# Two-layer graph kernel: four build chunks and two spread pieces moved into the mix stage, and another order of the head

## The edit

- Chunks 0 to 3 of the next batch and pieces 0 and 1 (tile 4) are done in the second phase of the mix, between its products. The window starts with seven pieces behind the turn of y, then groups of three chunks from chunk 4. The gate banks of chunks 0 to 3 and the waits for banks are set to fit, and ScalarE clears the column sums ahead of the window's gates.
- The spread takes tile 0 after tile 7. SyncE asks for tile 4 of the next batch before the second phase has ended, and for tiles 5, 6 and 7 between the last reloads.
- The head loads adj of batch 0 in growing squares: 512 columns of the tiles above, then the four tiles of the square, instead of whole rows.
- In the head VectorE does the additions of chunks 0 to 6 before any multiplication; U is turned and copied out in halves, by ScalarE (three) and VectorE (one); the loads of weight, bias and scale go from ScalarE's queue to SyncE's, behind adj; GpSimd clears the sums; ScalarE runs one sigmoid on a 128 x 1 tile at the start.

```diff
-BEHIND = (2, 2, 1, 2, 1, 2, 1, 2, 1, 1, 2, 1, 1, 1)
+BEHIND = (2, 2, 2, 2, 2, 1, 1, 2, 2, 1, 1, 0)
+FIRST = 4
+IN_MIX = 2
+IN_TURN = 3
+SUMS_AHEAD = 7
# mix_plan
-            ("rows", 1, [7, 8, 9, 10, 11, 15])]
+            ("rows", 1, [7]), ("piece", 0), ("rows", 1, [8]), ("piece", 1),
+            ("build", [0, 1, 2], [0, 1]),
+            ("rows", 1, [9, 10]),
+            ("build", [3], [2, 3]),
+            ("rows", 1, [11, 15])]
# chunk_groups, window_plan
-    return [[0]] + [list(range(c, c + 3)) for c in range(1, len(chunks), 3)]
+    return [list(range(c, c + 3)) for c in range(FIRST, len(chunks), 3)]
-    plan = [("piece", 0), ("piece", 1), ("turn", 0)] + [("piece", k) for k in range(2, n)]
+    plan = [("piece", IN_MIX), ("turn", 0)] + [("piece", k) for k in range(IN_MIX + 1, n)]
# the order of the spread
-    spread_order = list(range(EARLY, T)) + list(range(EARLY))
+    spread_order = list(range(EARLY, HALF)) + [0] + list(range(HALF, T)) + list(range(1, EARLY))
+    next_order = [row for row in spread_order if row >= EARLY]
# SyncE, behind the mix
+                if not last:
+                    load_next(b, t, par, 0)
                 sp.wait_ge(y_ready, PHASES * b + PHASES)
-                for row in range(HALF, T):
-                    load_again(b, par, row, HALF, CHUNK * (row // CHUNK + 1))
+                for k, row in enumerate(range(HALF, T, 2)):
+                    for near in (row, row + 1):
+                        load_again(b, par, near, HALF, CHUNK * (near // CHUNK + 1))
+                    if not last and k < IN_TURN:
+                        load_next(b, t, par, 1 + k)
# SyncE, head
-            for row in range(T):
-                load_row(0, 0, 0, row)
+            for g in range(G):
+                for row in range(CHUNK * g):
+                    sp.dma_start(rows[:, row, g * CW:(g + 1) * CW],
+                                 adj_rows[0, row][:, g * CW:(g + 1) * CW]).then_inc(square_in[g], 16)
+                for row in range(CHUNK * g, CHUNK * g + CHUNK):
+                    load_again(0, 0, row, 0, CHUNK * (g + 1))
# VectorE, around the norms of the mix
-                for phase in range(PHASES):
-                    norm0(b, par, phase)
+                norm0(b, par, 0)
+                if b < B - 1:
+                    build_first(b + 1, 1 - par)
+                norm0(b, par, 1)
# VectorE, head
-            dve.wait_ge(u_turned, 2)
-            dve.tensor_copy(by_node(u_right[:, :]), by_tile(ps_t)).then_inc(u_ready, 1)
-            dve.wait_ge(u_ready, 2)
-            build(0, 0)
+            for c in range(5):
+                add(0, 0, c)
+            dve.wait_ge(u_turned, 3)
+            dve.tensor_copy(by_node(u_right[:, :])[:, :, 0:T // 2], by_tile(ps_a, 0)).then_inc(u_ready, 1)
+            for c in range(5, SUMS_AHEAD):
+                add(0, 0, c)
+            for c in range(SUMS_AHEAD):
+                multiply(0, 0, c)
+            build(0, 0, chunk_groups(chunks)[1:])
# TensorE, head: two chunks and their gates in turn, before
-            for c in range(0, NCH, 2):
-                for k in (c, c + 1):
-                    build_chunk(0, 0, 0, k)
-                for k in (c, c + 1):
-                    gate_chunk(0, k)
+            for c in range(3):
+                build_chunk(0, 0, 0, c)
+            pe.wait_ge(left_stacked, 3)
+            turn_stack(0, ps_o)
+            for c in range(3, 5):
+                build_chunk(0, 0, 0, c)
+            pe.wait_ge(u_split, 5 + 3)
+            turn_stack(1, ps_a)
+            for c in range(5, SUMS_AHEAD):
+                build_chunk(0, 0, 0, c)
+            pe.wait_ge(u_ready, 4)
+            for c in range(SUMS_AHEAD):
+                gate_chunk(0, c)
+            for group in chunk_groups(chunks)[1:]:
+                for c in group:
+                    build_chunk(0, 0, 0, c)
+                for c in group:
+                    gate_chunk(0, c)
...
```

More of the change, by code:

```diff
@@ L33 @@
 EARLY = 4
+IN_MIX = 2
 LEAD = 8
-BEHIND = (2, 2, 1, 2, 1, 2, 1, 2, 1, 1, 2, 1, 1, 1)
+BEHIND = (2, 2, 2, 2, 2, 1, 1, 2, 2, 1, 1, 0)
 BY_ONES = 2
-CLEAR_AT = 1
+FIRST = 4
+IN_TURN = 3
+SUMS_AHEAD = 7
 KT = 8
@@ L89, in mix_plan @@
             diagonals(8),
+            ("turn_y",),
             ("rows", 1, [1]),
-            turn((3, 2), (2, 3), (3, 3)), ("turn_y",),
+            turn((3, 2), (2, 3), (3, 3)),
             ("rows", 1, [12, 2]),
@@ L99, in mix_plan @@
             turn((3, 9), (3, 10), (3, 11)),
-            ("rows", 1, [7, 8, 9, 10, 11, 15])]
+            ("rows", 1, [7]), ("piece", 0), ("rows", 1, [8]), ("piece", 1),
[3 more added lines that the diff above has]
+            ("rows", 1, [11, 15])]
 def chunk_groups(chunks):
-    return [[0]] + [list(range(c, c + 3)) for c in range(1, len(chunks), 3)]
+    return [list(range(c, c + 3)) for c in range(FIRST, len(chunks), 3)]
 def window_plan(T, chunks):
-    n = LEAD
+    n = IN_MIX + LEAD
     groups = chunk_groups(chunks)
-    plan = [("piece", 0), ("piece", 1), ("turn", 0)] + [("piece", k) for k in range(2, n)]
+    plan = [("piece", IN_MIX), ("turn", 0)] + [("piece", k) for k in range(IN_MIX + 1, n)]
     for group, behind in zip(groups, BEHIND):
@@ L203, in graph_layers @@
         zero = sb("zero", [P, 1])
+        warm = sb("warm", [P, 1])
         ps_a = pb("ps_a", [P, 2, CW])
@@ L219, in graph_layers @@
         adj_in = [sem(f"adj_in{r}") for r in range(T + EARLY)]
+        square_in = [sem(f"square_in{g}") for g in range(G)]
+        zero_set = sem("zero_set")
         x_in = [sem("x_in0"), sem("x_in1")]
@@ L267, in graph_layers, with gate_bank, by_tile @@
         turn_banks = [ps_t[:, 0, :], ps_t[:, 1, :], ps_c[:, :]]
-        gate_banks = [ps_a[:, 0, :], ps_a[:, 1, :], ps_v[:, :]]
-        def by_tile(ps):
-            return ps[:, :, :].rearrange("p b n -> p (b n)").bitcast(BF16).rearrange("q (t p) -> q p t", t=T)
+        def gate_bank(c):
+            if c < FIRST:
+                return (ps_a[:, 0, :], ps_v[:, :])[c % 2]
+            return (ps_a[:, 0, :], ps_a[:, 1, :], ps_v[:, :])[(c - FIRST) % 3]
+        def by_tile(ps, half):
+            return ps[:, half, :].bitcast(BF16).rearrange("q (t p) -> q p t", t=T // 2)
         block = ctx.enter_context(nc.Block())
@@ L290, in behind_the_mix @@
                     else:
-                        sp.wait_ge(u_ready, 2)
+                        sp.wait_ge(u_ready, 4)
                     for row in range(EARLY):
@@ L321, in load_next @@
             def load_next(b, t, par, n):
-                sp.wait_ge(row_used, T * b + n + 1)
-                load_row(b + 1, t + par, 1 - par, spread_order[n])
+                row = next_order[n]
+                sp.wait_ge(row_used, T * b + spread_order.index(row) + 1)
+                load_row(b + 1, t + par, 1 - par, row)
             def behind_the_spread(b, t, par, spread_before=True):
-                for n in range(T - EARLY):
+                for n in range(1 + IN_TURN, T - EARLY):
                     load_next(b, t, par, n)
@@ L333, in _ @@
             sp.dma_start(u_in, u.rearrange("(p t) r -> p t r", p=P)).then_inc(u_in_done, 16)
-            for row in range(T):
-                load_row(0, 0, 0, row)
+            for g in range(G):
[4 more added lines that the diff above has]
+                    load_again(0, 0, row, 0, CHUNK * (g + 1))
+            sp.wait_ge(weight_zero, 1)
+            for q in range(2):
+                half = slice(C * q, C * q + C)
+                sp.dma_start(weight2[half, half], weight).then_inc(const_in, 16)
+            sp.dma_start(bias_b[:, 0, :], bias.partition_broadcast(P)).then_inc(const_in, 16)
+            sp.dma_start(scale_b[:, :], w_scale.partition_broadcast(P)).then_inc(const_in, 16)
             sp.dma_start(xs[:, 0], x_tiles[0]).then_inc(x_in[0], 16)
@@ L353, in _ @@
             pool.memset(ident[:, :], 0.0).then_inc(ident_0, 1)
+            pool.memset(shared[:, :], 0.0).then_inc(sums_zero, 1)
             pool.wait_ge(ident_0, 1)
@@ L386, in build_chunk @@
                 bank = turn_banks[c % 3]
+                if b == 0 and j % CHUNK == 0 and j and g == 0:
+                    pe.wait_ge(square_in[j // CHUNK], 16 * j)
                 if first_of_row[j] == c:
@@ L390, in build_chunk @@
                     pe.wait_ge(sum_done, NCH * b + c - 2)
+                elif b > 0:
+                    pe.wait_ge(kt_done, NU * (b - 1) + done_by[NE - 3 + c])
                 for k, i in enumerate(blocks):
@@ L399, in gate_chunk @@
                 w = P * len(blocks)
-                if c >= 3:
+                if c in (2, 3, 4):
+                    pe.wait_ge(k_done, NCH * b + c - 1)
+                elif c >= 6:
                     pe.wait_ge(k_done, NCH * b + c - 2)
-                elif b > 0:
-                    if c < 2:
+                if b > 0:
+                    if c == 0:
+                        pe.wait_ge(y_out, PHASES * (b - 1) + 1)
+                    elif c == 1:
```

(119 more changed lines are left out.)

## What the kernel has to compute

```python
def layer0(x, W, U, w_scale):
    Ws = 0.5 * (W + jnp.swapaxes(W, -1, -2))
    A = sigmoid(U @ U.T)
    K = Ws * A[None, :, :]
    d = rsqrt(maximum(K.sum(axis=-1), 1e-12))
    K = K * d[:, :, None] * d[:, None, :]
    return w_scale * einsum('bnm,bmc->bnc', K, x)

def layer1(x, adj, weight, bias):
    support = einsum('bnf,fo->bno', x, weight)
    return einsum('bmn,bmo->bno', adj, support) + bias

x = layernorm(x + layer0(x, adj, U, w_scale))
x = layernorm(x + layer1(x, adj, weight, bias))
```

## Where the time went without the edit

| | before |
|---|---|
| time, median of 3 runs | 937.29 us (935.94 to 937.37) |
| the profiled execution: its time, its span | 937.61 us, 935.8 us |
| TensorE matmul busy | 857.8 us (92%) |
| VectorE busy | 584.0 us (62%) |
| ScalarE, GpSimd busy | 328.6 us, 240.4 us |
| DMA moved | 227.59 MB, mean 243 GB/s |
| granted TensorE clock | 0.978 of full speed |
| chain that ended last | PE 72%, DMA 17%, DVE 8%, issue 2% |

### Profiler output for the unedited kernel

One profiled execution on the slowest core, in us unless ns is written; L12 is line 12 of the kernel. 1 busy time (PEld: TensorE's weight loads), 2 busy tenths in 40 slices (PEclk: granted clock), 3 DMA queues, 4 the chain that ended last, 5 costly groups with the idle time before them and its releaser, 6 DMA issues.

```text
span 935.8 us, 13580 instructions
## 1 busy us (share of the span) xinstructions
PE 857.8 (92%) x4794; PEld 415.2 (44%) x4832; DVE 584.0 (62%) x1633; ACT 328.6 (35%) x678; POOL 240.4 (26%) x230
## 2 busy tenths in 40 slices
PE   4669989999899989999899998999989998999994
PEld 3434435443444534545354543545345453454531
DVE  4970379653795348853697437965379644886325
ACT  4433234341443423334243433433244341433400
POOL 1830038000570006500183003800057000750000
PEclk8999999999999999999999999999999999999997
DMA  8942797459954698457983679645895459840751
GB/s 342 404 184 70 284 414 242 175 164 339 368 170 180 181 399 303 152 193 243 410 299 96 227 281 419 241 160 197 310 381 186 180 171 386 323 155 8 236 229 23
DMA packets 79780, 227.59 MB, mean 243 GB/s; under 512 B 38624, under 2 KB 38752, under 8 KB 63328
## 3 DMA queue, kind: packets, MB, share of 16 engines
q1 hardware_dynamic: 79264, 226.65, 65.9%
q10 hardware_dynamic: 448, 0.07, 0.0%
HBM read 222.50 MB, written 4.19 MB: 242 GB/s over the span
## 4 chain that ended last, share of the span: by engine, by line
PE 72%; DMA 17%; DVE 8%; issue 2%; SPq 1%; DVEq 0%
PE ps_a L464 25%; DMA rows<-in_adj 17%; PE ps_o L512 17%; PE ps_t L447 9%; PE ps_t L392 6%; PE ps_c L447 4%; PE ps_a L407 2%; PE ps_c L392 2%; PE ps_v L407 2%; PE ps_o L524 2%; PE ps_c L421 1%; DVE rows L721 1%; PE ps_v L498 1%; PE ps_c L416 1%; DVE rows L713 1%
## 5 line engine op out<-in xcount | busy, mean ns | idle before, releaser
L371 POOL TENSOR_TENSOR shared<-shared,rows 128x512 f32<-128x512 f32 (+2 forms) x224 | 239.7, 1070 | 592.1 <-ACT shared L657 512.1
L512 PE MATMUL ps_o<-rows,xs 128*64 128x512 f32 x1024 | 251.6, 614 | 16.5 <-DVE xs L786 15.5
L605 ACT ACTIVATE ps_a<-ps_a 128x512 f32<-128x512 f32 (+3 forms) x216 | 115.1, 533 | 282.4 <-PE ps_a L407 219.6
L464 PE MATMUL ps_a<-rows,shared 128*64 128x512 f32 x640 | 179.5, 604 | 2.9 <-DVE shared L754 2.9
L713 DVE TENSOR_TENSOR rows<-rows,ps_t 128x512 f32<-128x512 f32 (+3 forms) x216 | 133.6, 618 | 37.4 <-PE ps_t L392 36.1
L392 PE MATMUL ps_t<-ident,rows 128*128 128x128 f32 x760 | 128.5, 288 | 27.3 <-DMA rows<-in_adj 22.7
L392 PEld LDWEIGHTS ps_t<-ident,rows 128*128 128x128 f32 x760 | 86.0, 144 | 120.5 <-DVE rows L713 43.2
L721 DVE SCALAR_TENSOR_TENSOR rows<-rows,ps_a 128x512 f32<-128x512 f32 (+3 forms) x216 | 133.4, 617 | 3.5 <-ACT ps_a L605 1.1
L777 DVE TENSOR_TENSOR square<-ps_v,d_out 128x512 f32<-128x512 f32 x16 | 11.1, 691 | 189.9 <-PE ps_v L498 189.9
L512 PEld LDWEIGHTS ps_o<-rows,xs 128*64 128x64 f32 x1024 | 63.9, 137 | 134.6 <-issue 117.5
L447 PEld LDWEIGHTS ps_t<-ident,rows 128*128 128x128 f32 x640 | 69.1, 141 | 63.1 <-issue 56.6
(11 more groups left out here) (90 smaller groups left out, 697.7 us busy)
## 6 DMA issues: line engine op xcount, KB each, us to landing
rows<-in_adj SPq DMA_DIRECT2D x128, 1024.0 KB, 10.4
rows<-in_adj SPq DMA_DIRECT2D x128, 512.0 KB, 7.8
rows<-in_adj SPq DMA_DIRECT2D x64, 256.0 KB, 7.5
xs<-in_x SPq DMA_DIRECT2D x8, 512.0 KB, 6.9
out<-xs SPq DMA_DIRECT2D x7, 512.0 KB, 3.8
out<-xs SPq DMA_DIRECT2D x2, 256.0 KB, 2.6
rows<-in_L_gnn_U SPq DMA_DIRECT2D x1, 128.0 KB, 2.1
weight<-in_L_gnn_weight ACTq DMA_DIRECT2D x2, 16.0 KB, 4.6
```

The lines of the kernel that those rows point to most:

```text
L371: pool.tensor_tensor(acc, acc, rows[:, place(j, par), g * CW:g * CW + w], ALU.add).then_inc(acc_step, 1)
L464: last = pe.matmul(ps_a[C * half:C * half + C, phase, :], z[:, i], moving, start=first, stop=True, skip_group_check=True)
L512: last = pe.matmul(ps_o[C * q:C * q + C, h, :], xs[:, par, m, :], rows[:, place(m, par), g * CW:(g + 1) * CW], start=(m == spread_order[0] ...
L605: act.activation(gate_banks[c % 3][:, 0:w], gate_banks[c % 3][:, 0:w], ACT.Sigmoid).then_inc(gate_done, 1)
```

## On the chip

The kernel now needs 7.6% more time.

| | before | after |
|---|---|---|
| time, median of 4 runs | 936.62 us | 1007.79 us (1005.8 to 1010.0) |
| ratio | | 1.0761, 95% interval 1.0732 to 1.079 |
| span of the profiled execution | 935.8 us | 1008.2 us |
| TensorE matmul busy, granted clock | 857.8 us, 0.978 | 877.7 us, 0.958 |
| TensorE idle until adj rows landed | 23.1 us | 97.0 us |

The account below looks back on a forecast made before the run. The prediction took the DMA's unchanged bytes ahead of row 8 to bound each window. It summed 0.7 us a window (5 us in all) and 3.5 us in the head to about 929 us, range 917 to 940.

Parts of the forecast that it names:

- one piece of 0.86 us: Window: one spread piece, now left for after row 8, takes back some of the at most 2.4 us won.
- The mix gets 3.4 us of work that the window loses, at no net cost: Mix: it gets 3.4 us of TensorE work that the window loses, claimed to have no net cost.
- of 6.7 us at most 2.4 a window can be won: Window: row 8 lands near 246 us behind the same 12 MiB, used at 248.4; at most about 2.4 us won.
- The 0.7 us of it that the sum counts: Seven windows: gain taken as 0.7 us each, 5 us in all.
- The norm's wait is filled: Window: seven pieces and chunks 4 to 6 fill TensorE's wait for the norm; no separate size given.
- A new stall at tile 8 may lower the clock again: Window, at row 8: a new TensorE stall may lower the granted clock again; no separate size given.
- The head gives 3 to 4 us: Head: early additions and squares in order of use fill some of VectorE's 10 us; 3 to 4 us won.
- The strongest way to slower: Each window: row 8 stays the limit, TensorE stalls, restarts at half clock; 2 us worse each, 945 us; slower 0.19.
- the nearest rival: Window: loads of tiles 4 to 7 between reloads make tile 8 late; all reloads first gives 985 us or less.

## Afterwards

### Why the prediction was wrong

Forecast were 929 us (917 to 940), with 0.7 for faster; measured were 1007.8 us against 936.6.

A batch's period is a mix and then a window, in which TensorE takes pieces of the spread and chunks of the next build in one fixed program. A piece frees a tile of adj, and only then is the next batch's tile asked for.

**The main cause: the loads of adj for the next batch are asked for too late for the chunks that need them.** TensorE's waits for adj rise from 23.1 to 97.0 us. Of the 10.0 us that each of the seven periods got longer, 8.0 stand behind the use of tile 8, where these waits rose from 5.2 to 30.4 us in all. The part of the change that did it is the new order of the spread. It takes tile 0 ahead of tile 8, so tiles 8 to 15 are free, and their next loads asked for, two pieces later: with the old order alone put back the kernel took 971.5 us, 36 us less, and no wait for loads was left behind tile 8. With the new order kept and two pieces moved ahead, so that tiles 9 to 15 were free sooner, those waits were gone too, and the kernel took 987.6 us, 20 us less.

**The second cause: chunks 0 to 3, the only chunks whose adj is there in any case, left the window**, with the groups and the distribution of pieces made for that. With these put back too the kernel took 939.0 us, another 32 us less. This is another mechanism. The mix got 2.0 us a period shorter and the stretch up to tile 8 only 0.3 us longer (24.5 and 24.8 us): loads, and not TensorE's work, set when tile 8 can be used, so work taken out of that stretch only leaves a stall at its end (2.5 us at tile 8 on average, against 0.1). The stretch behind tile 8 got 3.0 us shorter, though no load was waited for there. In the first period of the slower kernel two things in it can be seen: behind a stall of 2.38 us at tile 8 four transposes, three gates and two pieces took 4.6 us at a granted clock of 0.67, not 3.1 us, and TensorE waited 1.1 us for VectorE ahead of the column sums. How the 32 us divide between the chunks moved and the groups and pieces around them is open, since they were put back together.

The rest of the change (pieces 0 and 1 in the mix, SyncE's interleaved order, the new head) costs 3 us together (939.0 us against 935.7 in the same runs). Put into the kernel before by itself, the new spread order made it 1084.5 us, 148 us slower; so the other parts of the change soften it, and the parts do not simply add.

Step by step:

- *The step that failed: the prediction counts what changes up to tile 8 and, behind it, no more than one piece of 0.86 us.* It says nothing of when the loads behind tile 8 are asked for, a term put at nothing without a reason. It measured 8.0 us a period, 56 us in all. In the first window the load of tile 10 was asked for at 133.7 us before, ahead of the use of tile 8 at 136.1; after, at 146.4 us, behind the stall for tile 8 that ended at 141.6. A load that nothing else delays took 4.85 us there, and one or two pieces of 0.86 us and a group of chunks do not cover it. How many pieces lie between release and use (5 to 2 before, 2 to 1 after) can be counted in the two programs, without a run.
- *The mix gets 3.4 us of work that the window loses, at no net cost.* Wrong too: the mix got 4.0 us longer and the stretch up to tile 8 only 1.9 us shorter, 2.1 us a period or 15 us in all. Work moved ahead of the point that releases the reloads delays them.
- *The bytes that the DMA must move set when tile 8 is there, so of 6.7 us at most 2.4 a window can be won.* Right: the stretch up to tile 8 took 24.3 us after and 24.5 to 24.9 us in four kernels with more or less work in it, with the DMA at 0.96 to 1.03 of its time in the first window, and what it won, 1.9 us, is below 2.4. The 0.7 us of it that the sum counts came to nothing, because the mix grew by more.
- *The norm's wait is filled.* Right, 15.5 to 0.9 us, and worth nothing: with the old spread order and three chunks put under that wait it fell from 30.0 to 0.2 us while the wait for adj rose from 27.1 to 61.6 us, and the kernel took 976.9 us against 971.5. What ended TensorE's idle time first was not what bounded the window.
- *A new stall at tile 8 may lower the clock again.* It did. In the first window, behind a stall of 3.94 us, TensorE's work up to the next load took 4.77 us at a granted clock of 0.65; the same work behind the next load took 3.09 us. That is 1.7 us, against the 2 us that the way to slower allows a window. Over the whole kernel TensorE's busy time rose by 19.9 us (857.8 to 877.7), with the granted clock from 0.978 to 0.958 and the same arithmetic (up to 2.5 us of the rise may be matmul records that are missing from the trace of the kernel before).
- *The head gives 3 to 4 us.* It gave nothing: the first build ends at 65.0 us against 62.9, and at 62.5 to 63.5 us in the other kernels with this head. VectorE did 3.1 us more up to 30 us, but lost its gapless stretch behind it: TensorE waited 5.43 us for a row tile at 40.95 us. That the loads in squares end later than whole rows is an argument from 385 and 377 GB/s (397 and 377 before) and was not tried by itself.
- *The strongest way to slower* named a stall at tile 8 in each window, 2 us worse each, and 945 us (seven times 2 us on top of 929 are 943). The stall was there, 3.6 to 4.0 us in each of the seven windows, but not the chain behind it: one stall delays the pieces that free the next tiles, and those stall in turn (four loads of 4.70 to 4.93 us in the chain of the first window alone).

That the request order made tile 8 late, the nearest rival, was refuted: with all reloads first, as before, the kernel took 1018.8 us, 11 us more than with them interleaved, and tile 8 was used 27.7 us behind the mix and not 24.3. Open is why the kernel with the new order and two pieces moved ahead stayed 16 us above the one with the old order, though in both no load is waited for behind tile 8.

### What to carry to other kernels

Where one engine both frees buffers and uses what is loaded into them, write down for each buffer how much of that engine's program lies between release and next use, and hold it against the time of a load; a reordering that takes it below that turns each stall into the next. Work that needs no load is worth most inside a stretch that waits for loads: here such work, moved ahead of it, cost 4.0 us and gave back 1.9. An idle time ended by one thing is only worth filling if nothing else ends a moment later.

### What the runs showed of the hardware

- A load of one row tile (1 MiB, 8 KB a partition), issued by SyncE with little else in the queue, took 4.70 to 4.93 us from its issue until TensorE could go on, four times in a row; with the queue full, tile 8's took 11.95 us. The Trainium skill, DMA: Bandwidth & Descriptors, section Anatomy of one DMA — SWDGE (gpsimd) path, gives about 2.0 us and bytes over 436 GB/s for loads issued from GpSimd; an estimate from it for this size is 4.4 us, and the trace is 0.3 to 0.5 us above it.
- What a stall costs goes beyond the stall. In a kernel whose mean clock fell from 0.978 to 0.929, with the same arithmetic, TensorE's busy time rose from 857.8 to 916.6 us, 59 us, beside 127.0 us of waits for adj.
